# The next pair's x is fetched in steps 53 and 54 of an iteration, in place of steps 59 and 60

### Which function is being tuned?

```python
def _ssm_layer(x, A_log, Dp, W_dbc, W_dt, b_dt):
    A = -jnp.exp(A_log)
    dbc = jnp.einsum('ble,ce->blc', x, W_dbc)
    delta, Bm, Cm = jnp.split(dbc, [DT_RANK, DT_RANK + N_STATE], axis=-1)
    delta = jax.nn.softplus(jnp.einsum('blr,er->ble', delta, W_dt) + b_dt)
    dA = jnp.exp(delta[..., None] * A)
    dBx = (delta * x)[..., None] * Bm[:, :, None, :]
    _, hs = jax.lax.associative_scan(combine, (dA, dBx), axis=1)   # h = dA * h + dBx
    y = jnp.einsum('blen,bln->ble', hs, Cm)
    return y + Dp * x
for i in range(NUM_LAYERS):
    x = _ssm_layer(x, A_log[i], D[i], W_dbc[i], W_dt[i], b_dt[i])
    if i < NUM_LAYERS - 1:
        b, l, d = x.shape
        x = x[:, :l // 2 * 2].reshape(b, l // 2, 2, d).mean(axis=2)
```

### What does the change do?

The list of links of a chain, and the table of how many steps lie between two links, are edited. In the third layer's chain (k == 2) the two fetches of x stand behind "u" and ahead of "middle", in steps 53 and 54; "middle" keeps its step, since the three steps that lay between "u" and "middle" are now one each to the first fetch, to the second, and to "middle". Between the last "stack" and "b" there is now no step, where the two fetches had taken two. So "b", "c" and their copies of the third layer, the sum "keep" and the whole of the first layer's chain for the next pair stand two steps earlier: its first "turn" in step 64 in place of 66, its last link in step 109 in place of 111. The fetch still waits for the third layer's "delta".

```diff
@@ chain(k)
     for h in halves:
-        s += [("rest", h), ("raised", h), ("logged", h), ("delta", h), ("high", h), ("u", h), ("middle", h), ("low", h)]
+        s += [("rest", h), ("raised", h), ("logged", h), ("delta", h), ("high", h), ("u", h)]
+        s += [("xload", b) for b in range(2)] if k == 2 else []
+        s += [("middle", h), ("low", h)]
     s += [("reset", 0)] if k else []
     s += [("ustore", 0)] + [("stack", p) for p in range(3)]
-    s += [("xload", b) for b in range(2)] if k == 2 else []
@@ the table of delays
-AFTER = {("low", "rest"): 3, ("low", "b"): 3, ("stack", "b"): 0, ("xload", "b"): 0, ("laststore", "laststore"): 1, ("keep", "mean"): 3, ("last", "last"): 1}
+AFTER = {("low", "rest"): 3, ("low", "b"): 3, ("stack", "b"): 0, ("xload", "middle"): 1, ("laststore", "laststore"): 1, ("keep", "mean"): 3, ("last", "last"): 1}
```

### What did one profiled run look like?

How to read it: one execution, slowest core, us unless ns; L and a number is a source line. 1 busy time by engine, 2 the same in 40 slices (tenths; PEclk the granted TensorE clock), 3 DMA queues, 4 the chain that set the end, 5 groups by cost and what they waited for, 6 DMA issues and landing times. The chain is left out here.

```text
span 8685.3 us, 130398 instructions
## 1 busy us (share of the span) xinstructions
PE 6235.8 (72%) x43472; PEld 2525.8 (29%) x43472; DVE 7254.0 (84%) x7069; ACT 5481.4 (63%) x11398; POOL 6265.9 (72%) x4108
## 2 busy tenths in 40 slices
PE   5677667777777677777777676777777577768888
PEld 1222222222222222222222222222222245543333
DVE  6798888888888899988888898988888588865555
ACT  4576666666666677766666776766666455543333
POOL 4798888888888888888888888888888445530000
PEclk7788888788878888877888888888787699989999
DMA  4788888788888888888888888888887444430000
GB/s 159 244 277 270 269 267 268 265 274 271 273 268 268 267 286 279 279 268 264 269 267 267 274 279 270 278 271 269 267 271 271 152 122 127 131 98 7 7 7 7
DMA packets 979396, 1937.89 MB, mean 223 GB/s; under 512 B 583764, under 2 KB 666901, under 8 KB 978821
## 3 DMA queue, kind: packets, MB, share of 16 engines
q1 hardware_dynamic: 930500, 1918.43, 67.5%
q10 hardware_dynamic: 48320, 12.29, 0.9%
HBM read 1459.60 MB, written 438.45 MB: 219 GB/s over the span
## 5 line engine op out<-in xcount | busy, mean ns | idle before, releaser
L699 DVE TENSOR_TENSOR_SCAN h<-ps_d,b_x 128x750 f32<-128x750 f32 (+1 forms) x3584 | 5876.7, 1700 | 724.0 <-ACT ps_d L607 432.9
L607 ACT ACTIVATE ps_d<-ps_d,decay 128x750 f32<-128x750 f32 (+2 forms) x6144 | 3497.6, 630 | 1964.9 <-PE ps_d L824 1864.2
L736 POOL TENSOR_TENSOR b_x<-b_x,b_in 128x750 f32<-128x750 f32 x2048 | 3288.1, 1650 | 341.4 <-ACT c_out L593 189.1
L824 PE MATMUL ps_d<-stack,pick 128*128 128x238 bf16 (+6 forms) x9728 | 2109.6, 328 | 1304.2 <-DVE h L699 1230.5
L739 POOL TENSOR_TENSOR b_x<-b_x,b_in 128x750 f32<-128x750 f32 (+1 forms) x1536 | 2475.9, 1644 | 776.0 <-DMA b_x<-u_rows 766.7
L853 PE MATMUL ps_y<-h,c_out 128*32 128x256 f32 x21504 | 1899.9, 439 | 252.6 <-ACT y_sb L625 241.7
L824 PEld LDWEIGHTS ps_d<-stack,pick 128*128 128x128 bf16 x9728 | 751.7, 105 | 2963.1 <-DVE h L699 2313.3
L625 ACT ACTIVATE y_sb<-ps_y 128x512 f32<-128x512 f32 (+1 forms) x1408 | 838.3, 595 | 124.1 <-PE ps_y L853 117.3
L853 PEld LDWEIGHTS ps_y<-h,c_out 128*32 128x32 f32 x21504 | 485.9, 116 | 1046.5 <-ACT y_sb L625 510.2
L1688 POOL TENSOR_TENSOR root_ffn<-root_ffn,power_ffn 125x3 f32<-125x3 f32 x32 | 27.3, 852 | 706.5 <-DVE root_ffn L1001 706.5
L1651 DVE TENSOR_TENSOR weighted<-ps_m,active 128x375 f32<-128x375 f32 x512 | 257.6, 545 | 299.9 <-ACT active L1533 296.6
(11 more groups left out here) (168 smaller groups left out, 5526.9 us busy)
## 6 DMA issues: line engine op xcount, KB each, us to landing
b_x<-u_rows SPq DMA_DIRECT2D x1536, 750.0 KB, 5.4
y_scratch<-y_sb SPq DMA_DIRECT2D x384, 768.0 KB, 6.9
b_x<-u_rows SPq DMA_DIRECT2D x256, 748.0 KB, 5.2
spread<-rel_sc SPq DMA_DIRECT2D x128, 423.0 KB
y_scratch<-y_sb SPq DMA_DIRECT2D x128, 384.0 KB, 4.6
pos<-spread SPq DMA_DIRECT2D x128, 280.5 KB
stack<-part SPq DMA_DIRECT2D x96, 187.5 KB, 6.4
y_nat<-y_scratch SPq DMA_DIRECT2D x1024, 12.0 KB, 3.9
```

What stands on the lines that cost most here:

```text
L607: last = act.activation(d, d, ACT.Exp, scale=decay[:, stage, e:e + 1])
L699: dve.tensor_tensor_scan(h[:, g % 2, place * wide:(place + 1) * wide], ps_d[:, d_slot(stage, s), 0:wide], b_x[:, slot, half:half + wide], ...
L736: last = pool.tensor_tensor(b_u, b_u, b_in[0][:, 0:n], ALU.mult)
L824: last = pe.matmul(to[:, a:b], pick[:, r, :], stack[stage][:, q, a - j * n:b - j * n], start=True, stop=True)
```

### How long did it take before?

| what | value |
| --- | --- |
| median of three runs | 8664.68 us |
| the profiled execution | 8687.06 us |
| its span | 8685.3 us |
| VectorE busy over the span | 7254.0 us (84%) |
| GpSimd busy | 6265.9 us (72%) |
| TensorE busy | 6235.8 us (72%) |
| ScalarE busy | 5481.4 us (63%) |
| scans (L699), 3584 of them, all layers | 5876.7 us busy, 1700 ns each, 724.0 us idle ahead of them |
| products on GpSimd (L736, L739), 3584 of them | 3288.1 and 2475.9 us busy, 1650 and 1644 ns each |
| DMAs of b_x, 750 KB each | 5.4 us from issue to landing (median) |
| first and last transposition of x (L764) | 33.4 and 6446.0 us from the start |

### Faster or slower?

The kernel now needs 2.9% less time.

The changed kernel took 8427.54 us, the median of four runs (8420.68 to 8437.12); the kernel before took 8671.04 us beside it (8659.78 to 8687.25). The ratio is 0.971, with a 95% interval of 0.9685 to 0.9734: 2.9% or 243.5 us faster. The profiled execution has a span of 8432.3 us. The last scan begins at 6658.5 us in place of 6919.9, so the whole gain arose in the state space stage.

A forecast was written before the change was run, and what follows sets the result against it. VectorE's scans, about 1.64 us each, were taken to set the pace, GpSimd's products only just as fast. Gains of 143 and some 20 us, less 30, made about -130 us: 8535 us, range 8450 to 8625.

The forecast's parts named there:

- TensorE's wait for x at the turn: State space stage: each long wait shrinks from 12.4 to about 6 us, 22 times 6.5, so 143 us gained.
- ScalarE held by the issue of the second of x's two DMAs: On ScalarE: this hold stays, 3.7 us in one iteration and 7.2 in another, so nothing is gained.
- the earlier end of the first layer's chain: At the iteration's end: the chain no longer ends in the last step, which may bring some 20 us more.
- given back, as DMAs and GpSimd had caught up in the standstill: State space stage: 30 us come off the gain, since DMAs and GpSimd also used the scans' standstill to catch up.
- the scans stop once an iteration: At the first turn: TensorE waits for x, 297.2 us in 30 waits; the scans stood still 8.6 us in one iteration.
- x gains only the four steps between fetch and turn: Fetch six steps earlier, turn two: x gains some 6.5 us; the scans still stand about 2 us, not 8.6.
- The other side: Queues stay full, the second issue holds ScalarE 7.2 us each time, x lands as late: about 8750 us; slower 0.05.

### Why was the prediction wrong in its size?

The forecast was 8535 us (8450 to 8625), 0.87 for faster. The kernel got faster, by 243 us and not by 130, and ended at 8427.5, below the range. The main cause of the gain is the fetch's new place. With the fetch alone moved, and every other link in its place, the kernel took 8444.15 us beside 8672.51, 228 us less; counted the other way round, on top of the two earlier steps of the chain (8590.85 us with these alone), it brought 163.

The idle time ahead of the scans in the 30 full iterations, of 112 steps each, before and after the change, gives every term of the forecast its measured size (us):

| term | forecast | measured, by the steps in which the scans stood still |
| --- | --- | --- |
| TensorE's wait for x at the turn, the link that transposes it | -143 | -159 (steps 64 to 75: 318.0 to 159.3) |
| ScalarE held by the issue of the second of x's two DMAs | 0 | -40 (54 to 63: 58.7 to 18.7) |
| the earlier end of the first layer's chain, the links that prepare its operands | -20 | -95 (105 to 2: 176.9 to 82.1) |
| given back, as DMAs and GpSimd had caught up in the standstill | +30 | +44 (all others: 106.5 to 150.0) |

So the sum missed mainly by the chain's end and by the hold. The first term came near its size, but not for the reason given.

- **That the scans stop once an iteration because TensorE stands at the turn until x has landed, and that this is what the change can win.** Right. With the fetch alone moved the scans' waits for the exponentials fell from 431.0 to 201.7 us, which is the gain of 228. With no fetch at all the kernel took 8402.03.
- **That x gains only the four steps between fetch and turn, 6.5 us, so that a wait of 6 us stays and 143 us are won.** This step failed in its mechanism. It took the 25 us from issue to landing as fixed. In steps 53 and 54 x was through in 10.6 to 13.5 us in 22 of 28 pairs, and the turn waited for it in no iteration but the first ones. That a wait of 5.8 us stayed nevertheless, and 159 us were won beside the 143, is luck: TensorE now waited for "keep", a sum on GpSimd that shares the step with the turn once the chain stands two steps earlier, and that was done 23.4 to 25.3 us after the fetch's first issue. With the fetch alone moved, where the turn stands two steps behind that sum, the same idle time fell by 209 us (318.0 to 108.8). With the fetch in steps 56 and 57 x mostly took some 24 us still and 105 us were won, so the landing time depends on what flows beside x. With the bytes of b_x halved, x in its old place was through in less than 15 us in about half of the pairs, and in 19 at most; with x spread over 16 and 13 engines instead of 5, beside the full b_x traffic, it was through in 19.4 us at most, in a third of the pairs within 13, and the kernel took 8512.15 us beside 8650.47. So x was late because it went through five DMA engines that the dense b_x traffic of steps 59 to 66 kept busy (in the first 12 us of one fetch 89% of the 16 engines' time went to SyncE's packets); each of the two cures alone took away a part of the lateness. The Trainium skill, DMA: Bandwidth & Descriptors, section on why a DMA increments its semaphore by 16, says that a DMA uses the largest number of engines up to 16 that divides the slowest dimension of both of its sides, which comes to 5 for 125 partitions; the trace agrees, with 1510 packets for 1500 pieces and 1558 after the split.
- **That the hold of ScalarE by the second issue stays.** It was put at nothing, and it went, from 91.1 us of idle ScalarE to 1.1 (5.0 with the fetch alone moved), which gave the scans 40 us. It shrank with the backlog each time: to 24.4 us with the bytes of b_x halved, to 11.0 with the fetch over more engines. The Trainium skill, DMA: Bandwidth & Descriptors, section "Issuing engines are not separate DMA queues", calls the time to initiate a DMA usually small relative to the DMA; in the kernel before it was 3.3 to 7.6 us in nearly every iteration, beside 16 to 25 us until x had landed, and 0.8 at its least.
- **That the earlier end of the first layer's chain brings some 20 us.** This term was mis-sized most. With that alone the scans' idle time at the iteration's end fell by 94 us (176.9 to 83.4), where GpSimd and the scans had waited for the chain's last copies, and the kernel took 8590.85 us beside 8672.51, 82 us less. On top of the moved fetch it brought 17 (8444.15 to 8427.54), as a difference: 98 us less at the iteration's end, 50 more at the turn, where "keep" is now waited for, and 41 more elsewhere.
- **That 30 us come off, since DMAs and GpSimd used the standstill to catch up.** The size was near, 44 us, but it doesn't belong to the standstill at the turn. With the fetch alone moved that standstill went, and the idle time elsewhere grew by 3 us only (106.5 to 109.2). With the earlier chain alone the standstill stayed, and it grew by 49 (to 155.7). It comes with the stop at the iteration's end.
- **The other side**, a hold of 7.2 us each time and x as late against the turn as ever, about 8750 us, did not come. Nor do the two go together in the kernel before: in its six iterations with a hold of 6.1 to 7.6 us x was there 17 us after the first issue, and the scans stood still for 6.9 to 7.6 us around hold and turn, against 14.1 to 16.0 us in the others.

### What carries over to other kernels?

The time from issue to landing of a DMA is not a property of the DMA: where it shares its engines with dense traffic, moving it a few places in the order can halve it (24.5 us to 13 here), and more than the distance moved is gained. Count its packets against its pieces, to see over how many engines it is spread, before its lateness is taken for a matter of when it is issued. And when links are moved earlier on one engine, look for what they will then meet on the others: here the turn met a sum that GpSimd had not yet done. Where a change has two parts, try each alone, and compare the forecast with the measurement term by term: a wait of the size forecast stood at the turn here, and it was for something else.

### What did the runs show of the hardware?

By its packets, a fetch into 125 partitions went through 5 of the 16 DMA engines (10 packets more than the 1500 pieces for two DMAs, against 58 more for the four DMAs of 112 and 13 partitions). With little beside it, 0.81 MB in 12 us while the pipeline filled, x was through in 9.1 us over 5 engines and in 5.4 over 16 and 13; beside some 3 MB and more it took 16 to 25 us over 5, and 11 to 19 over 16 and 13. Beside dense traffic the issue of a second such fetch, 2.2 us behind the first, held ScalarE for 3.3 to 7.6 us; in a thinner stretch it took about 1 us or less in 17 of 29 iterations, and at most 4.4. In the kernel before the two outcomes traded: where the second issue was held for 6.1 to 7.6 us, x was there 17 us after the first, and where it was held for 3.3 to 5.6 us, 24 to 26 us after. The long hold was the cheaper outcome: it stopped the scans for 3.7 to 4.9 us in steps 54 to 63 and they stood still for 2.3 to 3.4 us at the turn (64 to 75), 6.9 to 7.6 in all, against 14.1 to 16.0 in all where the hold was short. What decides between the two was not tried and stays open.
